# Adjacency counts: register loads once a tile in place of once a group, and a ring of four one-hot slots in place of two

## The diff under test

The table of groups is laid out by tile: 8 first columns, then 8 numbers of visits. Each engine loads the sixteen once a tile, and the eight groups are written out one after the other in the tile's loop, on VectorE too. The number of visits so far isn't loaded: each engine keeps it in a register and adds one after each visit. The ring has four slots. The computation of the table loses one scan, one subtraction and two rows of its work array.

```diff
-RING = 2
+RING = 4
...
-            v(nc.vector.tensor_tensor_scan(total, ones, count, 0.0, ALU.mult, ALU.add))
...
-            nc.vector.tensor_copy(g.groups[:, :, 0], first)
-            nc.vector.tensor_copy(g.groups[:, :, 1], count)
-            nc.vector.tensor_tensor(g.groups[:, :, 2], total, count, ALU.subtract)
+            nc.vector.tensor_copy(g.groups[:, :, 0, :], first.rearrange("o (t q) -> o t q", q=PER))
+            nc.vector.tensor_copy(g.groups[:, :, 1, :], count.rearrange("o (t q) -> o t q", q=PER))
...
-            regs = three_registers(dve, "group")
-            with dve.Fori(0, NG, 1) as n:
-                first, count, before = group_of(nc, dve, g, n, regs)
-                with dve.Fori(0, count, 1) as j:
-                    c = step_start(nc, first + j * Q)
-                    slot = dve.snap((before + j) % RING)
-                    dve.wait_ge(s_used, before + j + 1)
+            table = [dve.alloc_register(f"group{k}") for k in range(2 * PER)]
+            done = dve.alloc_register("visits")
+            dve.reg_mov(done, 0)
+            with dve.Fori(0, T, 1) as t:
+                dve.reg_load(table, g.groups[0:1, bass.ds(t, 1), :, :].rearrange("o t k q -> o (t k q)"))
+                for k in range(PER):
+                    first, count = group_of(nc, dve, table, k)
+                    with dve.Fori(0, count, 1) as j:
+                        c = step_start(nc, first + j * Q)
+                        v = visits_of(dve, done)
+                        slot = dve.snap(v % RING)
+                        dve.wait_ge(s_used, v + 1)
...                     (mine, low, wait for mine, high: as before, with v for before + j)
+                        dve.reg_alu(done, done, 1, ALU.add)
...
             def group(n, k):
-                first, count, before = group_of(nc, pe, g, n, regs)
+                _, count = group_of(nc, pe, table, k)
                 bank = acc[k % 4]
                 pe.wait_ge(s_copied, n + 1)
                 nc.tensor.matmul(bank[:, 0:W16], g.zeros[:, 0:P], g.zeros[:, 0:W16], start=True, stop=False)
                 with pe.Fori(0, count, 1) as j:
-                    slot = pe.snap((before + j) % RING)
-                    pe.wait_ge(s_hot, before + j + 1)
+                    v = visits_of(pe, done)
+                    slot = pe.snap(v % RING)
+                    pe.wait_ge(s_hot, v + 1)
...
                     last.then_inc(s_used, 1)
+                    pe.reg_alu(done, done, 1, ALU.add)
...
             def step(t, u, i):
                 after = not isinstance(t, int)
+                pe.reg_load(table, g.groups[0:1, bass.ds(t, 1), :, :].rearrange("o t k q -> o (t k q)"))
                 for k in range(PER):
                     group(t * PER + k, k)
...
-def three_of(nc, eng, table, n, regs, least, most, last):
-
-    eng.reg_load(regs[:2], table[0:1, bass.ds(n, 1), 0:2].rearrange("o n k -> o (n k)"))
-    before = eng.value_load(table[0:1, bass.ds(n, 1), 2], min_val=0, max_val=last)
+def group_of(nc, eng, table, k):
+
     why = "made by edge_tables within these bounds"
-    first, count = (eng.snap(r) for r in regs[:2])
+    first, count = (eng.snap(r) for r in (table[k], table[PER + k]))
     return (nc.s_assert_within(first, 0, C - 1, skip_runtime_bounds_check_because=why),
-            nc.s_assert_within(count, least, most, skip_runtime_bounds_check_because=why), before)
+            nc.s_assert_within(count, 1, -(-C // Q), skip_runtime_bounds_check_because=why))
+
+def visits_of(eng, done):
+
+    return eng.snap(done, min_val=0, max_val=NG * -(-C // Q))
...
-        g.groups = sb("groups", [1, NG, 3], I32)
+        g.groups = sb("groups", [1, T, 2, PER], I32)
```

More of the change, by code:

```diff
@@ L157, in edge_tables @@
         flat = ph.sb("flat", [1, 2, NG])
-        work = ph.sb("work", [1, 5, NG])
+        work = ph.sb("work", [1, 3, NG])
         tiles = ph.sb("tiles", [1, 5, T])
@@ L252, in _ @@
             dve.wait_ge(s_fl, 16)
-            first, count, total, ones, upto = (work[:, k, :] for k in range(5))
+            first, count, ones = (work[:, k, :] for k in range(3))
             low_t, first_t, steps_t, total_t, upto_t = (tiles[:, k, :] for k in range(5))
@@ new lines, in _ @@
+            with dve.Fori(0, T, 1) as t:
[7 more added lines that the diff above has]
+                        dve.wait_ge(s_used, v + 1)
+                        nc.vector.scalar_tensor_tensor(slot_of(mine, slot).rearrange("p a q -> p (a q)"), g.key_group[:, bass.ds(c, Q)],
+                                                       g.group_number[:, bass.ds(t * PER + k, 1)], g.key_hi[:, bass.ds(c, Q)],
+                                                       ALU.is_equal, ALU.mult).then_inc(s_mine, 1)
+                        nc.vector.tensor_tensor(slot_of(low, slot).rearrange("p a n q -> p (a n) q"), g.lanes[:, :, :],
+                                                g.key_lo[:, bass.ds(c, Q)].unsqueeze(1).to_broadcast([P, P, Q]), ALU.is_equal)
+                        dve.wait_ge(s_mine, v + 1)
+                        nc.vector.tensor_tensor(slot_of(high, slot).rearrange("p a k n q -> p (a k) n q"),
+                                                num1[:, :, :].unsqueeze(1).to_broadcast([P, Q // 2, W16, 2]),
+                                                slot_of(mine, slot).rearrange("p a (k q) -> p (a k) q", q=2).unsqueeze(2)
+                                                .to_broadcast([P, Q // 2, W16, 2]), ALU.is_equal).then_inc(s_hot, 1)
+                        dve.reg_alu(done, done, 1, ALU.add)
@@ L380, in _ @@
             pe.sem_inc(s_used, RING)
-            regs = three_registers(pe, "group")
+            table = [pe.alloc_register(f"group{k}") for k in range(2 * PER)]
+            done = pe.alloc_register("visits")
+            pe.reg_mov(done, 0)
             pe.sem_inc(s_copied, 4)
@@ L2623, in row_number @@
     return nc.vector.scalar_tensor_tensor(out, src, float(REL), kind, ALU.mult, ALU.add)
-def three_registers(eng, name):
-    return [eng.alloc_register(f"{name}{k}") for k in range(3)]
-def three_of(nc, eng, table, n, regs, least, most, last):
-    eng.reg_load(regs[:2], table[0:1, bass.ds(n, 1), 0:2].rearrange("o n k -> o (n k)"))
-    before = eng.value_load(table[0:1, bass.ds(n, 1), 2], min_val=0, max_val=last)
+def group_of(nc, eng, table, k):
     why = "made by edge_tables within these bounds"
-    first, count = (eng.snap(r) for r in regs[:2])
+    first, count = (eng.snap(r) for r in (table[k], table[PER + k]))
     return (nc.s_assert_within(first, 0, C - 1, skip_runtime_bounds_check_because=why),
-            nc.s_assert_within(count, least, most, skip_runtime_bounds_check_because=why), before)
-def group_of(nc, eng, g, n, regs):
-    most = -(-C // Q)
-    return three_of(nc, eng, g.groups, n, regs, 1, most, NG * most)
+            nc.s_assert_within(count, 1, -(-C // Q), skip_runtime_bounds_check_because=why))
+def visits_of(eng, done):
+    return eng.snap(done, min_val=0, max_val=NG * -(-C // Q))
 def node_rows(table):
```

## The computation

```python
src = randint(..., (100000,), 0, 3125)
dst = (3125 * uniform(..., (100000,)) ** 2.0).astype(int32)      # low numbers are hit more often
_o = argsort(dst, stable=True); src = src[_o]; dst = dst[_o]
...
agg = jax.ops.segment_sum(norm[:, None] * h[src], dst, num_segments=3125)   # branch L0, four times
agg = jax.ops.segment_sum(proj[src] * attn[:, :, None], tgt, ...)           # branch L1
s = jax.ops.segment_sum(ee, dst, ...)                                       # branch L3
```

## Baseline

| what | before |
| --- | --- |
| median of 3 runs | 8063.68 us |
| the profiled execution: time, span | 8061.53 us, 8058.4 us |
| PE busy, whole span | 4429.0 us (55%) |
| DVE busy, whole span | 4016.5 us (50%) |
| ACT busy, whole span | 1712.8 us (21%) |
| POOL busy, whole span | 2618.5 us (32%) |
| adjacency counts, from the first to the last visit | about 66 to 868 us of the span |
| visits (x299), groups (x200) | L350, L353, L356; L390, L399 |

### Its profile

The page is one execution under the profiler, slowest core; times in us unless marked ns, Lnnn a source line. Parts: engine busy times, 40 slices in busy tenths (PEclk is TensorE's granted clock), DMA queues, the critical chain, the costliest instruction groups (busy, mean ns, idle before and its releaser), DMA issues. The chain is left out here.

```text
span 8058.4 us, 87566 instructions
## 1 busy us (share of the span) xinstructions
PE 4429.0 (55%) x17662; PEld 2276.4 (28%) x17663; DVE 4016.5 (50%) x6142; ACT 1712.8 (21%) x2531; POOL 2618.5 (32%) x2742
## 2 busy tenths in 40 slices
PE   4666476126992555349455665556664444430484
PEld 2333375112441222334222332222332222210121
DVE  6654385698995796236122333123332111227895
ACT  0234211015882321235001111001110000010252
POOL 0000000400000000100677776777776777740000
PEclk7877587667995677779667787677786666655797
DMA  0233474425662454225556666566665555553443
GB/s 27 93 118 126 153 261 168 148 90 157 179 181 92 185 216 174 87 81 199 168 164 190 197 202 189 157 179 194 200 199 162 159 160 161 162 150 113 130 136 107
DMA packets 515804, 1252.04 MB, mean 155 GB/s; under 512 B 72276, under 2 KB 301834, under 8 KB 495590
## 3 DMA queue, kind: packets, MB, share of 16 engines
q0 software_dynamic: 174992, 568.57, 24.3%
q1 hardware_dynamic: 324866, 593.31, 22.4%
q10 hardware_dynamic: 15876, 89.38, 2.8%
HBM read 989.44 MB, written 261.55 MB: 155 GB/s over the span
## 5 line engine op out<-in xcount | busy, mean ns | idle before, releaser
L2312 POOL DMA_INDIRECT rel1s_rows<-rel_table,rel1s_at x848 | 815.0, 961 | 308.1 <-issue 220.0
L2312 POOL DMA_INDIRECT rel0s_rows<-rel_table,rel0s_at x848 | 815.0, 961 | 288.0 <-issue 222.7
L2312 POOL DMA_INDIRECT rel2s_rows<-rel_table,rel2s_at x848 | 803.4, 947 | 290.2 <-issue 212.7
L2407 PE MATMUL rel2s_acc<-rel2s_rows,rel2s_hot 128*128 x848 | 469.8, 564 | 569.6 <-SPq L2300 549.1
L2407 PE MATMUL rel0s_acc<-rel0s_rows,rel0s_hot 128*128 x848 | 409.6, 496 | 456.2 <-SPq L2300 437.0
L2407 PE MATMUL rel1s_acc<-rel1s_rows,rel1s_hot 128*128 x848 | 409.1, 495 | 455.0 <-SPq L2300 449.9
L1446 PE MATMUL gatx_acc<-gatx_w,gatx_feat 128*65 128x400 f32 x1600 | 541.0, 501 | 32.6 <-DVE gatx_w L1348 32.6
L1720 POOL DMA_INDIRECT mixa_y<-y_sorted,g_rank x25 | 23.7, 950 | 1564.2 <-PEq L75 1556.9
L395 PE MATMUL adj_acc<-adj_high,adj_low 128*128 x1196 | 336.7, 418 | 74.7 <-DVE adj_high L356 55.4
L1906 PE MATMUL mamb_acc<-mamb_st,g_ident 128*128 128x512 f32 (+1 forms) x448 | 256.8, 740 | 208.1 <-DVE mamb_st L1897 208.1
L1203 DVE CUSTOM_DVE_ANT_0 gatm_junk<-gatm_srow,gatm_gone 128x3200 bf16<-128x3200 f32 x100 | 343.2, 3488 | 43.2 <-DMA gatm_gone<-absent 38.6
(11 more groups left out here) (528 smaller groups left out, 8730.1 us busy)
## 6 DMA issues: line engine op xcount, KB each, us to landing
mamb_bc<-dbc SPq DMA_DIRECT2D x64, 1600.0 KB, 6.6
agg_strip<-strips SPq DMA_DIRECT2D x100, 800.0 KB, 5.8
gatx_adj<-adj SPq DMA_DIRECT2D x200, 400.0 KB, 3.1
adj<-adj_counts SPq DMA_DIRECT2D x25, 1600.0 KB, 6.2
latx_adj<-adj SPq DMA_DIRECT2D x100, 400.0 KB, 3.1
rel_table<-rel0p_prod POOLq DMA_DIRECT2D x25, 1536.0 KB, 5.3
rel_table<-rel0s_prod ACTq DMA_DIRECT2D x25, 1536.0 KB, 6.1
rel_table<-rel1s_prod ACTq DMA_DIRECT2D x25, 1536.0 KB, 6.2
```

The source lines that it names most:

```text
L2312: pool.indirect_dma_start(rows[:, u, k, :], None, table, bass.IndirectOffsetOnAxis(ap=at[:, n:n + 1], axis=0)).then_inc(s_in[u], 16)
L2407: nc.tensor.matmul(acc[a][:, :], to, row[:, 0:2 * D], start=fresh and k == 0, stop=False)
```

## Expected

TensorE's path through the adjacency stage was taken to set the time: 175 + 25 - 77 = 123 us from loads, plus 25 from four slots, less 30, leaves 118 us saved, so 7945 us, range 7895 to 7995 us.

## On the chip

The kernel now needs 4.2% less time.

The changed kernel took 7724.67 us, the median of 8 runs (7717.83 to 7729.18), against 8063.34 us for the kernel before in the same comparison (8050.92 to 8068.0). The ratio is 0.9582, 95% interval 0.9572 to 0.9593: 339 us less, where 118 us less had been forecast.

The account below looks back on a forecast made before the run.

Parts of the forecast that it names:

- Placing the idle time on the register loads: Adjacency stage: TensorE's 200.0 us idle before groups' first matmuls is register loads; 175 us of it goes.
- The sum: Adjacency stage on TensorE: 175 + 25 - 77 = 123 us from loads, 25 from four slots, 30 off, leaving 118 us.
- The step that failed most: Adjacency stage: busier TensorE may get a clock below 0.75; with the first tiles' smaller gain, 30 us taken off.
- the term on the first tiles: First tiles, many visits a group: least gain, VectorE busy 77.5 of 104 us; shares the 30 us taken off.
- The load of sixteen: One load a tile on either engine: 237 ns per further number, 3.9 us each, 97 us over 25 tiles.
- VectorE's side: Adjacency stage: VectorE needs only 451 + 97 = 548 us and can run ahead; 107.0 us of its idle is for slots.
- The ring: Adjacency stage: four slots may take away 25 of the 55.4 us that TensorE waits for `high`.
- The way to end slower: Adjacency stage: 9 us a load on both engines in turn, ring empty, takes back 225 us; about 8090 us, chance slower 0.05.

## Afterwards

### Why the prediction was wrong: right direction, a third of the size

**The main cause.** The change acts in one stage, which counts the edges into a dense table, group by group. At every change of group, VectorE and TensorE each ran a chain of register instructions with two loads from SBUF in it, on VectorE 2.0 us from the first load to the first operation, of which about 1.3 us stood idle. The change removes nearly all of it on both engines: a group of one visit went from 2.92 to 1.37 us on VectorE, and the stage from 800 to 473 us. VectorE set the time of the stage in both kernels: 450 us of work and 350 us idle before, 428 and 45 after, and by the trace it waited for TensorE in 8 us of the idle time before and in none after. The removal counts only when it is made on both. With four slots, the kernel took 8041.56 us with loads once a group on both engines, 8051.57 us with them on VectorE alone, 8045.08 us with them on TensorE alone, and 7724.67 us with them on neither. When VectorE alone kept them, TensorE waited 251.7 us for its output; when TensorE alone kept them, the row had VectorE wait 319.0 us for slots. With one of the two loads and its register work taken out on both engines, the kernel with four slots took 7905.99 us.

**Placing the idle time on the register loads was right, if one counts the register work around them.** The prediction read TensorE's 200.0 us of idle time before a group's first matmul as loads, against the row, which named ScalarE's copies. After the change it was 24.2 us.

**The sum was worked out on TensorE alone.** It gave 684 us for the stage (802 less 118), and VectorE, at 548 us, seemed to have time to spare. It came out for a stage limited by TensorE, and in idle time it was not far off: 148 us less idle time on TensorE was forecast (175 and 25 at the groups' starts, 25 of waiting for VectorE, less 77 for the new load), and 184 us less was measured (269 us idle before, 85 after). What it missed is the busy time.

**The step that failed most: the clock, and with it TensorE's busy time.** The prediction took 30 us off the gain, because a busier TensorE might be granted a lower clock and the first tiles would gain least, and left TensorE's 531 us of work otherwise as they were. The opposite happened. The granted clock of the stage rose from 0.78 to 0.98, at the upper level, 2.4 GHz, for 96% of the stage where before it had been 55%, and TensorE's busy time for the same matmuls fell from 531 to 388 us. Forecast plus 30, measured minus 142: that is 172 of the 209 us by which the stage's gain was missed. It is a booking on TensorE's account. On VectorE's account the same 327 us are 306 us less idle time and 21 us less work, with no clock in them; what the clock did was to take TensorE out of the way. The half of the term on the first tiles held: their first 104 us fell by 28 us, 27%, the whole stage by 41%. The clock went with the gaps that the chain leaves: 0.76 to 0.79 with the full chain on either engine, 0.87 with it halved, 0.95 (two slots) and 0.98 (four) with it gone from both. With TensorE's loads still there and four more matmuls of zeros a group, it was 0.95. The Trainium skill, "TensorE: Matmul & The Clock Gate", sections on HAM oscillation (HAM is that page's name for the clock gate) and on psum-queue depth-cycling, says that an array which idles again and again between bursts swings between full and half rate. The direction in these runs agrees (0.78 with the gaps, 0.98 without), and the prediction had it reversed.

How much of the gain needs the clock rise isn't shown. With the zeros in its gaps and a clock of 0.95 the kernel took 8058.74 us, not less, but the zeros themselves were 181 us of work. With 531 us of busy time as before and 85 us idle as after, TensorE alone would need 616 us, an estimate from the two profiles, and would hold the stage, which took 473 us. So without the rise some of the gain, at most about 143 us, would not have come. No run had the short chain at the low clock, and the split stays open.

**The load of sixteen was priced two to three and a half times too high.** From 300 ns for one number and 537 ns for two, the prediction took 237 ns for each further one, and 3.9 us for sixteen. Sixteen took 1.107 us on TensorE at the median and 1.95 us on VectorE. Two points from two different places in the chain were no basis for a slope: from 537 ns for two to 1107 ns for sixteen it is 41 ns a number. At the groups' starts, where this term stood, 123 us less idle time was forecast and 176 us measured (200.0 to 24.2), 53 us more. Against it the 25 us that four slots were to take from TensorE's waits for `high` didn't come (55.4 us before, 56.2 after), so all of TensorE's idle time was missed by 36 us alone (148 against 184). That one error offsets part of the other is luck. The Trainium skill, "DMA: Bandwidth & Descriptors", section on latency and other measured facts, gives about 600 ns as the floor of a `tensor_load`. The loads of one number, 294 ns on VectorE at the median, and of two, 527 ns, lie below it; the measurement decides.

**VectorE's side was taken for a lesser one.** The prediction gave VectorE 548 us, too little to set the time beside TensorE's 684, and read 107 us of its idle time as waiting for slots. With four slots and the old loads that share was still 111.4 us, though the trace shows no waiting in it, so it was the same register chain under another name, and the old chain held the stage at 791 us on VectorE alone. In the changed kernel the chain shows as idle time at a tile's start alone: VectorE works 428 of 473 us and stands idle for 43 us, each time behind a load of sixteen.

**The ring.** The prediction gave four slots about 25 us. They are worth 62 us when the loads are gone (7786.79 us with two slots), and 16 to 22 us with the loads left as they were. With the old loads VectorE never waited for a slot when it had four, so there was little for them to give. Why they give 62 us without the loads was not tried.

**The way to end slower that the prediction named** needed 9 us for a load of sixteen; the longest took 2.4 us.

### What to carry to other kernels

Idle time at a loop's boundary that a row puts down to another engine may be the engine's own sequencer: look up its loads, register operations and asserts in that stretch, and see whether they run without a pause up to the next operation. Where two engines in a producer-consumer pair both run such a chain, shortening one gives nothing (8052 and 8045 us against 8042) and shortening both gives everything (7725 us), so an experiment on one engine would have thrown a good change away. Work out the stage's time on each of the engines, and ask of each what its own sequencer adds. Load many numbers once, and count in a register what can be counted. Short gaps on TensorE can go with a low clock (0.76 to 0.79 here with the full chain, 0.98 without it), so their removal may give back more than their own length.

### What the runs showed of the hardware

In this stage a register load from SBUF took 294 to 301 ns at the median for one number, 527 to 546 ns for two and 1.1 us for sixteen on TensorE. On VectorE the load of sixteen took 1.10 to 1.12 us in nine of the first ten tiles and 1.90 to 2.37 us in the other fifteen; with the old loads on TensorE alone, its median there was 1.10 us. Single loads of two numbers were as slow as 1.93 us too:

```profile
L2641 PEldq TENSOR_LOAD <-g_groups x200: 530/546/1932, 60.3 to 713.0; - x100
L2641 DVEq TENSOR_LOAD <-g_groups x200: 521/539/1908, 62.8 to 707.7; - x100
```

(The kernel with half the loads, by source line; ns min/median/max.) The median hides this tail: adding up all the recorded loads of the kernel before gives 223 us on VectorE, where 200 times the two medians gives 164. Why some are slow, and why the load of sixteen changes over, was not tried.

The register work around the loads cost more than the loads: of the 2.0 us chain on VectorE, the two loads were 0.82 us.
